# Second FFN stage: turning the spread scores after the fourth down product instead of before it

### Which function is being tuned?

```python
y = _ffn(y, g2, be2, W2a, b2a, W2b, b2b)        # the second FFN stage of the kernel
...
x = x + y_of_cross_attention
h = _layernorm(x, axis=-1)
scores = jnp.einsum('bsd,d->bs', h, w_router)
top_scores, top_idx = jax.lax.top_k(scores, S // 2)   # routed: half of the tokens of a batch
```

### Which lines change?

In TensorE's order of a batch, the turning of the spread scores of the batch before (with its waits) stands after the down product that follows up product 5, which is the fourth of the batch (chunk 3), and no longer before it. Nothing else differs.

```diff
             def body(b, i, par, first, last):
                 for f in range(NF):
                     ffn.up_product(pe, b, f)
-                    if f == 5 and not first:
-                        pe.wait_ge(ffn.s_xT, NT * b + NT)
-                        rk.spread_scores(pe, b - 1, ffn.side[0])
                     if f >= 2:
                         if first:
                             pe.wait_ge(m_w2.s_lo, f - 1)
                         ffn.down_product(pe, b, f - 2)
+                    if f == 5 and not first:
+                        pe.wait_ge(ffn.s_xT, NT * b + NT)
+                        rk.spread_scores(pe, b - 1, ffn.side[0])
```

### Where does the old version spend its time?

The page is one execution under the profiler, slowest core; times in us unless marked ns, Lnnn a source line. Parts: engine busy times, 40 slices in busy tenths (PEclk is TensorE's granted clock), DMA queues, the critical chain, the costliest instruction groups (busy, mean ns, idle before and its releaser), DMA issues. The chain is left out here.

```text
span 2557.4 us, 30818 instructions
## 1 busy us (share of the span) xinstructions
PE 2447.5 (96%) x10706; PEld 1958.8 (77%) x10706; DVE 1487.5 (58%) x2671; ACT 951.8 (37%) x1540; POOL 542.0 (21%) x588
## 2 busy tenths in 40 slices
PE   6889999999999997999999999999899999999997
PEld 4468788887888875777877877877678888888886
DVE  7568999889998897466666666665441221212121
ACT  4444444444444443333333333333432222222222
POOL 3211211212112121143433433433110000000000
PEclk8989999999999998999999999999899999999999
DMA  5621111111111113222222222222320110110111
GB/s 177 233 73 41 54 68 40 40 40 52 65 44 40 40 50 135 93 93 83 83 98 82 82 98 82 82 99 83 103 64 4 33 33 0 33 33 14 19 17 17
DMA packets 87745, 167.55 MB, mean 66 GB/s; under 512 B 13796, under 2 KB 14284, under 8 KB 87302
## 3 DMA queue, kind: packets, MB, share of 16 engines
q1 hardware_dynamic: 77958, 141.55, 16.0%
q0 software_dynamic: 9728, 25.24, 4.2%
HBM read 97.18 MB, written 66.28 MB: 64 GB/s over the span
## 5 line engine op out<-in xcount | busy, mean ns | idle before, releaser
L764 DVE TENSOR_TENSOR cf_hidl<-cf_up,cf_hidh 128x512 fp32r<-128x512 f32 x128 | 88.5, 691 | 553.6 <-ACT cf_hidh L753 553.6
L729 PE MATMUL bf_acc<-weights,bf_hidh 128*128 128x512 f32 x1024 | 346.7, 400 | 1.2 <-DVE weights L194 1.2
L729 PE MATMUL af_acc<-weights,af_hidh 128*128 128x512 f32 x1024 | 343.4, 397 | 0.0
L217 PE MATMUL bf_up<-bf_xTh,spectra 128*128 128x512 f32 x1024 | 323.5, 397 | 1.5 <-issue 1.5
L217 PE MATMUL af_up<-af_xTh,weights 128*128 128x512 f32 x1024 | 322.5, 396 | 0.0
L217 PEld LDWEIGHTS bf_up<-bf_xTh,spectra 128*128 128x128 f32 x1024 | 193.5, 189 | 49.2 <-issue 1.8
L1020 DVE TENSOR_TENSOR a_ta<-a_ta,a_tb 128x512 f32<-128x512 f32 x288 | 228.5, 793 | 2.2
L217 PEld LDWEIGHTS af_up<-af_xTh,weights 128*128 128x128 f32 x1024 | 192.9, 188 | 46.4
L729 PEld LDWEIGHTS bf_acc<-weights,bf_hidh 128*128 128x128 f32 x1024 | 192.8, 188 | 45.6 <-DVE weights L194 1.4
L729 PEld LDWEIGHTS af_acc<-weights,af_hidh 128*128 128x128 f32 x1024 | 192.8, 188 | 43.5
L764 DVE TENSOR_TENSOR bf_hidl<-bf_up,bf_hidh 128x512 fp32r<-128x512 f32 x128 | 87.9, 687 | 215.1 <-ACT bf_hidh L753 214.9
(11 more groups left out here) (166 smaller groups left out, 4086.1 us busy)
## 6 DMA issues: line engine op xcount, KB each, us to landing
y_mid<-tokens SPq DMA_DIRECT2D x32, 512.0 KB, 4.5
tokens<-y_mid SPq DMA_DIRECT2D x16, 1024.0 KB, 7.7
b_x<-in_x SPq DMA_DIRECT2D x16, 1024.0 KB, 5.6
out<-rk_u SPq DMA_DIRECT2D x16, 1024.0 KB, 4.3
tokens<-in_x SPq DMA_DIRECT2D x30, 512.0 KB, 7.2
tokens<-rows_by_rank SPq DMA_DIRECT2D x16, 512.0 KB, 4.3
weights_raw<-in_W SPq DMA_DIRECT2D x4, 1024.0 KB, 14.6
weights_raw<-in_W SPq DMA_DIRECT2D x8, 512.0 KB, 9.5
```

What stands on the lines that cost most here:

```text
L217: last = pe.matmul(out, a, b, start=(n == 0), stop=(n == len(pairs) - 1))
L729: last = pe.matmul(self.acc[t][:, :], a, b, start=(f == 0 and n == 0), stop=(f == self.nf - 1 and n == 2), skip_group_check=True)
L764: self.nc.vector.tensor_tensor(self.hid[1][:, f % 2, :], self.up[f % 2][:, :], self.hid[0][:, f % 2, :].bitcast(F32), ALU.subtract)\
```

### How long did it take before?

| what | before |
|---|---|
| time, median of 3 runs (lowest to highest) | 2557.18 us (2555.07 to 2558.36) |
| the profiled execution: time / span | 2559.22 us / 2557.4 us |
| TensorE (PE) busy | 2447.5 us, 96% of the span |
| VectorE (DVE) busy | 1487.5 us, 58% |
| ScalarE (ACT) busy | 951.8 us, 37% |
| GpSimd (POOL) busy | 542.0 us, 21% |
| mean granted TensorE clock, share of full | 0.983 |

### Did it help?

The edit saved 0.54% of the run time.

| what | before | after |
|---|---|---|
| time, median of 4 runs (lowest to highest) | 2557.02 us (2555.07 to 2558.36) | 2541.36 us (2540.68 to 2544.02) |
| ratio after / before, 95% interval | | 0.9946 (0.9934 to 0.9959) |
| span of the profiled execution | 2557.4 us | 2539.8 us |
| mean granted TensorE clock | 0.983 | 0.983 |
| start of one turning to start of the next, second stage, mean of 14 | 48.11 us | 47.05 us |

The changed kernel is 15.7 us faster, 0.54%.

The account below looks back on a forecast made before the run. TensorE was taken to bound the second stage; removing 13.7 us of waits plus 14 x 0.16 us of lost overlap takes about 16 us off, giving 2541.5 us, range 2537.5 to 2548.

Parts of the forecast that it names:

- the wait for VectorE's last score: Second stage, at the turning: TensorE waits in 14 batches, 13.7 us in all, 1.5 us at most; the wait goes.
- lost matmul overlap: TensorE at each of 14 waits: about 0.16 us of overlap between successive matmuls is lost, and comes off with the wait.
- The down product is long enough to hide the wait: TensorE ahead of the turning: the 2.88 us down product exceeds the longest wait, 1.5 us, so the scores should be there.
- The readers of the turned scores lose nothing: Counts still begin behind hidden_lo of chunk 5, earlier than now; the last count keeps 1.0 us slack before TensorE's next inputs.
- The danger: Counts slip 2.88 us with the turning; TensorE waits 1.9 us in 15 batches, about 2569 us; slower by over 0.2%: 0.03.

### Why was the prediction right?

**Main cause.** TensorE bounds the second FFN stage, and its only regular gap there was the wait for VectorE's last score in front of the turning: 13.7 us in 14 of 15 batches. Put behind the fourth down product, the turning finds the scores there; the wait disappears from the trace, and a batch takes 47.05 us instead of 48.11 us. Over the 14 distances between turnings that is 14.8 us of the measured 15.7 us; the first turning's own wait of 1.36 us lies ahead of them. With its overlap the sum is 16.4 us, 0.7 us more than the medians differ by; the runs of one kernel lie up to 3.3 us apart, so this rest cannot be placed.

**The wait is the whole gain, not the order.** With TensorE's old order kept and the wait removed from its other end (GpSimd's adds held back until the scores are spread) the kernel took 2542.01 us against 2541.36 us for the new order. With both at once (and the fourth score moved ahead of the hidden values of chunk 4) it took 2541.52 us. Whichever way the wait goes, the time is the same, and it can be gained only once.

**The size.** The prediction was 2541.5 us, from 13.7 us of waiting plus 0.16 us of lost matmul overlap at each of 14 waits, about 16 us. The overlap is slightly larger: from the second turning to the last, the waits before add up to 12.3 us in 13 batches, and the batches became 14.8 us shorter, so (14.8 - 12.3) / 13 = 0.19 us went with each wait. When the turning was moved one pair of products further, 21.7 us of new waits made 14 batches 24.5 us longer, 0.20 us with each. That the forecast met the median within 0.2 us is partly luck, where the runs of one kernel lie 3.3 us apart.

**The down product is long enough to hide the wait.** It was argued that its 2.88 us exceeds the longest wait of 1.5 us. After the change the score was spread 1.3 to 3.1 us before TensorE came to the turning, in every batch. The score itself is as slow as before (1.77 us, and 0.99 us for its spreading, in the batch shown); the change hides its lateness and does not cure it. In the old place TensorE would still have waited in 14 of the 15 batches, 0.6 to 1.5 us: the distance from the score to the turning, less the 2.81 us that the down product takes there.

**The readers of the turned scores lose nothing.** It was argued that the counts start behind the hidden values of chunk 5, which wait for that same down product, so that the later turning does not hold them up, and that TensorE's transposes of the next inputs keep their 1.0 us of slack behind the last count. After the change the turning ended at 1385.75 and the counts began at 1386.65, behind the hidden values; the combination of the counts, which follows the last of them, began at 1395.87, and the transposes at 1396.79. Before, these two stood at 1407.01 and 1407.97: a distance of 0.92 us after against 0.96 us before.

**The danger was real, but further off than it was priced.** The strongest case against the change was that the counts would slip with the turning, by 2.88 us, and TensorE would then wait 2.88 - 1.0 = 1.9 us for the last of them in each batch. That price left out VectorE's own idle time: after the change it is idle for 2.29 us between the counts behind chunk 5 and the hidden values of chunk 6. With the turning one pair of products (5.6 us) further back, the counts did wait for the turning and began 4.7 us later than after the change, counted from the hidden values of chunk 5. That idle time shrank to 0.12 us and so took up 2.2 us of the slip, and the slack of about 1.0 us behind the last count took up more; TensorE waited for the rest, about 1.6 us. It did so in 14 batches, 21.7 us in all, and the kernel took 2568.83 us, 12 us more than the kernel before. An estimate from these rows: a slip of 2.88 us would have moved the last count by only 2.9 - 2.2 = 0.7 us, less than the slack, and cost TensorE nothing; no run tried this. By that estimate the start of the counts behind the hidden values of chunk 5, though it holds in the trace, was not needed for the gain. By the same estimate the changed kernel could turn 0.9 + 2.2 + 1.0 = about 4 us later before TensorE would wait for the counts, and 5.6 us overran that by the 1.6 us measured. The change sits between two bounds: not before the scores are there, and not so late that the last count ends after TensorE comes to the next inputs.

### What carries over to other kernels?

When the bounding engine waits at one small step for a slower one, put ahead of it a piece of its own work that depends on neither, longer than the longest wait in the trace; the gain is the sum of the waits plus the lost overlap at each. Before moving the step back, find what starts its reader: if that is the very piece of work that moves ahead, the reader does not lose. Moved further back it loses once the delay exceeds the reader's idle time and the slack behind it, as here, where one more pair of products cost 27.5 us. And ask why the other engine is late: here one wait on GpSimd would have given the same time.

### What did the runs show of the hardware that was not expected?

VectorE's score operation and the spreading of a score are slowed by adds that run on GpSimd at the same time. In the kernel before, the 64 score operations (two inputs in SBUF) take 0.68 us in the shortest case and 1.79 us in the longest, and the spreadings 0.29 to 1.20 us. With GpSimd's adds held back, all lie within 0.678 to 0.689 us and 0.285 to 0.291 us. VectorE's two groups in the run with the adds held back (min/median/max in ns):

```profile
L1219 DVE CUSTOM_DVE_ANT_0 spectra_raw<-rk_rec,spectra_raw x64: 678/683/689, 1095.2 to 1844.2; 128x512 f32<-128x512 f32 x64
```

```profile
L1222 DVE TENSOR_SCALAR spectra_raw<-spectra_raw,rk_scores x64: 285/287/291, 1095.9 to 1844.9; 128x128 f32<-128x128 f32 x64
```

GpSimd gains too: its four adds take 4.63 us instead of 5.54 us. Beside the same adds, hidden_lo, which reads one of its two inputs from PSUM, kept its 0.69 us (at 1389.92 in the kernel before). The extra time of a score, 1.79 - 0.68 = 1.1 us, is close to one GpSimd add, 4.63 / 4 = 1.16 us.

The Trainium skill, page "SBUF — State Buffer", section "Who interferes with whom", says that VectorE and GpSimd share one pair of SBUF ports under an exclusive lock. By it, a VectorE operation with two SBUF inputs contends with a GpSimd operation that reads SBUF, and one in a two-port mode, which a tensor_scalar can enter, contends with GpSimd too; the loser is blocked for the whole instruction; an operation with at most one SBUF input outside those modes is not touched. The traces here agree in all of this that they show: who is slowed, who is not (hidden_lo's 0.69 us), and that the loss is about one add long. The ports and the mode of the spreading are not seen in a trace, so the lock is not shown here; that the adds cause the delay is.
